# Moving the two x transposes of a slot ahead of its up products, beside the four h transposes

## What was changed

The x transposes of slot s+1 now stand at the head of step s, directly ahead of the h transposes of slot s-1. The load of the register of the next weights stays where it was, behind the up products. Since the transposed x is now there before the up products have read the last xgt_hi, ScalarE's copy to xgt_hi waits for the up products too.

```diff
             def transposed(s):
                 wait(act, xgt_done, s.value(1, 1))
+                wait(act, up3_done, s.value())
                 act.copy(xgt_hi[:, :, :], xgt_ps).then_inc(xgthi_ready, 1)
...
                 pe.reg_mov(down_at_w, up_at_w)
                 pe.reg_mov(up_at_w, next_at_w)
+                if (s + 1).within(SLOTS):
+                    transpose_x(s + 1)
                 if d.within(SLOTS):
                     wait(pe, h_ready, d.value(1, 1))
                     wait(pe, htlo_ready, d.value())
...
                     mm.then_inc(up3_done, 1)
                 if (s + 1).within(SLOTS):
-                    transpose_x(s + 1)
                     read_next(s + 1)
```

## The computation

```python
x = x + gnn(_layernorm(x), adj, Wq, Wk, Wv)
# the experts, on xt = _layernorm(x).reshape(-1, 256)
logits = xt @ Wg + bg
top_vals, top_idx = jax.lax.top_k(logits, 2)
gate_w = ...softmax(top_vals) scattered to (tokens, 8)
def body(y, expert):
    w1, w3, w2, g = expert          # (256,512), (256,512), (512,256), (tokens,)
    h = jax.nn.silu(xt @ w1) * (xt @ w3)
    return (y + g[:, None] * (h @ w2), None)
x = x + y
```

## The kernel as it stood

| | before |
|---|---|
| median of 3 runs | 942.9 us |
| profiled execution, its own time | 941.95 us |
| its span | 940.2 us |
| TensorE products busy | 898.6 us (96%) |
| VectorE busy | 474.3 us (50%) |
| ScalarE busy | 465.4 us (49%) |
| GpSimd busy | 548.3 us (58%) |
| TensorE's share of the chain that ended last | 85% |
| longest wait of TensorE in the expert phase (down products, for w_lo) | 9.5 us, once |

### One profiled run, no edit

One profiled execution on the slowest core, in us unless ns is written; L12 is line 12 of the kernel. 1 busy time (PEld: TensorE's weight loads), 2 busy tenths in 40 slices (PEclk: granted clock), 3 DMA queues, 4 the chain that ended last, 5 costly groups with the idle time before them and its releaser, 6 DMA issues.

```text
span 940.2 us, 21437 instructions
## 1 busy us (share of the span) xinstructions
PE 898.6 (96%) x5830; PEld 810.6 (86%) x5831; DVE 474.3 (50%) x1443; ACT 465.4 (49%) x1101; POOL 548.3 (58%) x488
## 2 busy tenths in 40 slices
PE   7999999999749999999999999999999999999994
PEld 6999999899638888888888888888888888888883
DVE  4788888887555444444443343343334344334331
ACT  3788888787644434343344443334343434434341
POOL 2234888878835677776655555555555555555542
PEclk9999999999879999999999999999999999999998
DMA  8673777664543455544433333332333333333331
GB/s 292 215 252 117 108 110 120 101 117 97 116 92 52 51 56 54 56 56 51 59 56 56 56 56 55 51 56 50 56 56 56 50 56 55 52 55 56 56 51 22
DMA packets 66829, 75.85 MB, mean 81 GB/s; under 512 B 10967, under 2 KB 58199, under 8 KB 66784
## 3 DMA queue, kind: packets, MB, share of 16 engines
q0 software_dynamic: 30160, 35.69, 26.8%
q1 hardware_dynamic: 36624, 39.61, 17.8%
HBM read 39.87 MB, written 35.40 MB: 80 GB/s over the span
## 4 chain that ended last, share of the span: by engine, by line
PE 85%; DMA 5%; POOL 3%; issue 3%; DVE 2%; ACT 2%; POOLq 0%; DVEq 0%; ACTq 0%
PE bank_r L1315 23%; PE bank_g L1315 22%; PE bank_x L1315 19%; PE bank_v L1455 6%; PE bank_m L1398 4%; PE bank_v L1315 4%; PE bank_v L1438 3%; DMA out<-y,kept 2%; POOL table L599 2%; PE bank_x L1348 1%; DMA xg<-tokens,kept 1%; DMA table<-kept,kept 1%; PE bank_m L1404 1%; POOL packed L647 1%; POOL packed L650 0%
## 5 line engine op out<-in xcount | busy, mean ns | idle before, releaser
L640 POOL DMA_INDIRECT out<-y,kept x135 | 214.9, 1592 | 185.6 <-DMA out<-y,kept 68.8
L1263 DVE TENSOR_TENSOR ht_lo<-bank_v,ht_hi 128x512 fp32r<-128x512 f32 x135 | 93.4, 692 | 209.2 <-ACT ht_hi L821 209.2
L630 POOL DMA_INDIRECT xg<-tokens,kept x135 | 134.7, 998 | 95.4 <-issue 57.8
L1267 DVE TENSOR_TENSOR h<-bank_g,h 128x512 f32<-128x512 f32 x135 | 93.4, 692 | 179.1 <-PE bank_g L1315 177.4
L1315 PE MATMUL bank_r<-w_hi,ht_hi 128*128 x540 | 164.3, 304 | 11.0 <-DVE w_lo L883 9.5
L1315 PE MATMUL bank_r<-w_hi,ht_lo 128*128 x540 | 153.3, 284 | 0.0
L1315 PE MATMUL bank_r<-w_lo,ht_hi 128*128 x540 | 153.1, 283 | 0.0
L848 ACT ACTIVATE y<-bank_r,kept 128x256 f32<-128x256 f32 x135 | 64.0, 474 | 171.3 <-PE bank_r L1315 97.4
L825 ACT ACTIVATE h<-bank_x 128x512 f32<-128x512 f32 x135 | 80.7, 598 | 91.1 <-PE bank_x L1315 91.1
L1315 PE MATMUL bank_x<-up_hi,xgt_hi 128*128 x270 | 118.0, 437 | 1.0 <-DVE xgt_lo L1134 1.0
L753 ACT CAST xgt_hi<-bank_v 128x256 fp32r<-128x256 f32 x135 | 50.5, 374 | 136.5 <-PE bank_v L1438 136.5
(11 more groups left out here) (168 smaller groups left out, 1904.6 us busy)
## 6 DMA issues: line engine op xcount, KB each, us to landing
x_in<-in_x SPq DMA_DIRECT2D x32, 256.0 KB, 5.7
up_raw<-in_w SPq DMA_DIRECT2D x16, 512.0 KB, 5.4
out<-x SPq DMA_DIRECT2D x32, 256.0 KB
tokens<-xn SPq DMA_DIRECT2D x32, 256.0 KB
w_raw<-in_w SPq DMA_DIRECT2D x8, 512.0 KB, 6.0
xg<-tokens,kept POOLq DMA_INDIRECT x135
out<-y,kept POOLq DMA_INDIRECT x135, 3.8
table<-kept,kept POOLq DMA_INDIRECT x96, 5.5
```

Source lines behind the costliest of these rows:

```text
L630: pool.indirect_dma_start(xg[:, q, :], None, tokens_dram[0:rows, :], bass.IndirectOffsetOnAxis(gather_id[:, s.place(4):s.place(4) + 1], 0)) \
L640: pool.indirect_dma_start(out[:, :], bass.IndirectOffsetOnAxis(scatter_id[:, s.place(4):s.place(4) + 1], 0), y[:, q, :], None, compute_op= ...
L1263: dve.tensor_tensor(ht_lo[:, :, :], ht_ps, ht_hi[:, :, :], ALU.subtract).then_inc(htlo_ready, 1)
L1267: dve.tensor_tensor(h[:, :], up3_ps[:, :], h[:, :], ALU.mult).then_inc(h_ready, 1)
```

## Timing with the edit

The kernel needs nearly the same time, 0.4% more.

The changed kernel took 947.21 us (median of 14 runs, 940.61 to 951.08) against 942.56 us (median of 14 runs, 940.05 to 945.92) of the kernel before. The ratio from the comparison of these runs is 1.004, with a 95% interval of 1.0024 to 1.0057: slower by 0.4%, 3.8 us. This ratio is estimated from the runs of both kernels and is not the quotient of the two medians, which alone differ by 4.65 us.

The account below looks back on a forecast made before the run. The prediction took TensorE's unbroken run, 4.84 us per slot, to bound the expert phase. It summed 942.9 us, 0 for the moved transposes, 0.8 for the start and a little for late slots to 944.0 us, range 941.6 to 949.0.

Parts of the forecast that it names:

- a signal on TensorE's path: Main slots: delay from VectorE's end of xgt_lo to TensorE's start, 0.14 us seen at half clock, estimated 0.10 at full clock.
- No switching cost, nothing gained: TensorE in each slot: two x transposes cost 0.11 us each wherever they stand, so 0.22 us out, 0.22 in.
- The wait for xgt_lo just fits: Head of a main slot: xgt_lo ends 706.83 us, TensorE asks at 706.95; the 0.12 us left covers an estimated 0.10.
- the strongest way to the slower side: Main slots: the 0.14 us also holds, leaving with jitter 0.04 us a slot, some 130 times, 5.2 us; about 949 us.
- The start, 0.5 to 1 us: First slots: slot 2's x transposes, awaiting their gather, hold back slot 1's up products and the weight copies; 0.5 to 1 us.
- A little for late slots: Late slots: a small unspecified addition to the sum 942.9 + 0 + 0.8, giving 944.0 us.

## Review

### Why the prediction was right in its main lines and where it was off

The forecast was 944.0 us in a range of 941.6 to 949.0, with no gain and a small loss; the change cost 0.4%, 3.8 us, with a median of 947.21 us. Direction and mechanism were right, but the sum had 1.1 us, and the larger chance (0.54) stood on a change within 0.2%, against 0.38 on slower. That the range reached 949 us was owed to a signal on TensorE's path that then cost nothing; that it covered the loss which did come is in part luck.

**The main cause.** The change asks for the gathered rows of the next slot about 3.2 us sooner, and in the first 36 steps they are often not there yet. With the new order in steps 0 to 35 alone the kernel was slower by 0.36% (ratio 1.0036, 1.0019 to 1.0053); with it in all later steps alone by 0.11% (0.9993 to 1.0030). There are two places. At slot 2 TensorE waits 4.5 to 7.1 us for the gather instead of at most 2.4 us; the up products of slot 1 stand behind it, and ScalarE's and VectorE's copies of the last down weights queue behind these. In steps 4 to 35 a gather stands on GpSimd behind a scatter-add and a table store, and where an add waits for the one before to land, the gather comes too late. With step 1 in the old order alone the loss was 0.20%, with the table store moved behind the gather alone 0.29%, and with both together 0.12%, an interval that holds zero (0.9992 to 1.0033). The intervals of these ratios overlap. That the loss sits in these two places rests on the traces, in which the waits of each place go with its edit; how much each place costs on average is less well known, since it varies from one execution to the next.

**No switching cost, nothing gained: right.** The prediction read 0.11 us per transpose wherever it stands. After, two and four transposes side by side cost 0.22 and 0.44 us, as apart.

**The wait for xgt_lo just fits: right, with more room than stated.** The x transposes also need xgt_lo, the low half of the slot before. I had left 0.12 us between the end of VectorE's subtraction that makes it and the moment TensorE asks, and reckoned 0.10 us for the signal. It was 0.21 us (708.29 to 708.50), and TensorE never waited for it in the main slots. The subtraction started 1.04 us after the last up product had started (706.84 to 707.88), where it was 1.12 us before (705.29 to 706.41), which makes up nearly all of the difference; why it starts sooner the traces do not settle. So the strongest way to the slower side that I named, 0.04 us a slot for this signal, did not happen.

**The start, 0.5 to 1 us: right in mechanism, uneven in size.** The forecast was that the x transposes of slot 2, waiting for their gather, would hold back slot 1 and with it the weight copies. This came as described. Up to the first down products it cost 2.55 us in one profile and 0.5 us in another of the same kernel (24.25 us against 23.75), and nothing in one where the gather landed early, because the first down products also wait for a DMA of table entries, which brings them no sooner than some 23 us after the start. What I left out was the clock: after a wait of 5 to 7 us the up products of slot 1 run at half clock, 0.43 us each and not 0.23, so that the twelve took 4.72 us (2.56 + 2.16) and not 2.75. But the wait for the weights that follows is then shorter, 5.46 us and not 9.54, and TensorE is back at full clock sooner. At the down products of slot 4 the two profiles of the change are 2.03 us behind the kernel before and 0.29 us ahead of it (47.60 and 45.28 us against 45.57). With the old order in step 1 this distance was 44.89 to 45.72 us in four profiles, so only the larger of these losses stands clear of the scatter.

**"A little for late slots": the term that failed.** I gave some 0.3 us to it. Slots 5 to 36 took 153.54 and 152.09 us in the two profiles of the change, and 152.54 us with the new order in steps 0 to 35 alone, against 150.25 us before: 3.3, 1.8 and 2.3 us. In a fourth profile, with only step 1 in the old order, it was 0.65 us, so this loss too varies with the execution. With the store behind the gather it was gone (150.43 and 150.40 us in two kernels; 31 steady periods are 150.44). In the kernel before TensorE never waited for a gather there, but the sign stood in its rows: the gathers were issued only some 4.4 us ahead of the head of the step in which the new order uses them (slot 11: 313.88, and slot 9's h transposes at 318.32), and 2.1 us ahead where an add had waited (slot 13: 325.87, and 328.01). In the changed kernel TensorE waited for gathers that had been issued 4.0 to 5.3 us before. The old order had the length of the up products as a reserve.

**A term that was missing.** The new order costs 0.0065 us in every main slot: 86 periods take 417.37 to 417.39 us in six profiles with it and 416.81 us in the two without, 0.85 us over some 130 slots. The mere presence of ScalarE's new wait does not cost it, since the kernel with the new order in steps 0 to 35 has this wait in all its slots at 416.81 us; but in the old order the up products are through by then and the wait ends at once, so a cost of the wait where it holds ScalarE back is not excluded. Which of TensorE's instructions lengthens the period stays open; the products of bank_g that begin a pair take 394 ns in the mean against 389.

From the x transposes of slot 0 to the last down products the kernel before took 675.29 us and the two profiles of the change 680.90 and 676.80: 5.6 and 1.5 us more. The start has 2.0 and -0.3 of it, slots 5 to 36 have 3.3 and 1.8, the main steps 0.5 in both, and the slots between -0.2 and -0.5. The mean is 3.6 us, beside the measured 3.8 and, in a second comparison with the kernel before (ratio 1.0053), 5.0 us. The kernel before has only one profile in this.

### What to carry to other kernels

Where TensorE's run is unbroken, moving an operation within it gains nothing unless the switch itself costs time, and that can be read from the spacing of starts; what the move does change is when each input must be there. So for every input of the moved operation set the new moment of need against the moment at which it arrives, in each stage and not only in the steady one: an input that nobody waits for may still arrive with less reserve than the move takes away. Read that reserve at its smallest, in the steps where an issuing engine was held up, and not only in a typical one. On an engine that issues several DMAs in order, put the one that the bottleneck needs first.

### What the runs showed of the hardware that I had not expected

- The time from the issue of an indirect gather to its landing varies widely, from 2.8 to 10.6 us in the changed kernel between 250 and 345 us. The row on GpSimd is 0.98 us long, but the gather of slot 2 held the chain for 10.58 us in the first profile of the change. The Trainium skill, "Perfetto Trace Analysis", section "Per-instruction lifecycle: what the profiler-reported window actually captures", says that a DMA's movement of data lies outside the window that the profiler reports; the trace agrees, with 0.98 beside 10.58 us.
- After waits of 1.50 and 2.36 us TensorE kept its full clock: granted clock 1.00, the two x transposes took 0.44 us. After waits of 4.97 to 7.10 us it ran at half, granted clock 0.50: the x transposes took 0.69 us, and the first up products stood 0.43 us apart. After one of 4.50 us the x transposes still took 0.44 us, and the up products behind them stood 0.43 us apart; at full clock it is 0.23. The Trainium skill, "TensorE: Matmul & The Clock Gate", section "Wait — 56ns, not 53.3ns?", gives 426.7 ns for 512 columns cold and 215.7 ns warm, that is at 1.2 and at 2.4 GHz. The cold figure agrees with the 0.43 us here; warm, the starts stand 0.23 us apart in this kernel (ten in 2.29 us, 285.06 to 287.35 in the kernel before), more than the page has.
- The new order changed a period in which TensorE's run is unbroken either way from 4.847 to 4.853 us, the same to 0.02 us in 86 periods from kernel to kernel.
